# Transposed values copied as 32-bit elements, a seventh column for ScalarE in every second chunk, and another order on two engines

### Which function is being tuned?

```python
x = x + _L0_conv_ref(_ln_c(x), L0_conv_kernel)      # _L0_conv_ref(v): depthwise 3x3 conv of v, plus v
t = _to_tokens(x)                                   # one token per image point
t = t + _L0_ffn_ref(_ln_t(t), L0_ffn_W1, L0_ffn_b1, L0_ffn_W2, L0_ffn_b2)
x = _from_tokens(t, x)

def _qlinear(x, W, b):                              # q_mul: 5 exponent, 2 mantissa bits; q_acc: 5 and 10
    y = q_acc(jnp.einsum('bsk,nk->bsn', q_mul(x), q_mul(W)))
    return q_acc(y + q_mul(b))
h = jax.nn.relu(_qlinear(x, W1, b1))
y = _qlinear(h, W2, b2)
```

### Which lines change?

The transposed values are copied as 224 32-bit elements in each partition in place of 448 16-bit ones; the bytes are the same. From chunk 28 on, ScalarE normalises 7 columns of the odd chunks and 6 of the even ones, and VectorE 1 and 2. On ScalarE a step now begins with the first convolution copy, normalises in one piece, and has the other convolution copies, the square roots and the casts in another order. On VectorE the normalisation comes after the bias additions, and `scale` ahead of the set-up work `build`.

```diff
-        xt = sb("xt", [P, 2, TOK // 2], U16)
+        xt = sb("xt", [P, 2, TOK // 4], F32)
...
-            return FIRST_ACT_COLS if n < UNIT else ACT_COLS
+            return FIRST_ACT_COLS if n < UNIT else ACT_COLS + n % 2
...
-                    nc.scalar.activation(xt[:, e % 2], xt_ps[:, 0:TOK // 2].bitcast(U16),
+
+                    nc.scalar.activation(xt[:, e % 2], xt_ps[:, 0:TOK // 2].bitcast(F32),
                                          ACT.Identity).then_inc(xt_copied, 1)
...
+                    save_conv(r, c, t, 0, 1)
                     if ffn_in(t - 3):
                         cast_y(r, c - 3, 1)
                     if ffn_in(t - 1):
                         copy_xt(r, c - 1)
                     if norm_in(t + 1):
-                        normalise(r, c + 1 + LOOP, 0, ACT_COLS // 2)
-                    save_conv(r, c, t, 0, 1)
-                    if norm_in(t + 1):
-                        normalise(r, c + 1 + LOOP, ACT_COLS // 2, ACT_COLS)
+                        normalise(r, c + 1 + LOOP, 0, 3, first=True)
+                        normalise(r, c + 1 + LOOP, 3, CW, last=True)
                     if ffn_in(t - 1):
                         cast_hid(r, c - 1, 0)
+                    save_conv(r, c, t, 2, 3)
+                    if ffn_in(t + 1):
+                        root_t(r, c + 1)
                     save_conv(r, c, t, 1, 2)
                     save_conv(r, c, t, 3, C)
-                    if ffn_in(t + 1):
-                        root_t(r, c + 1)
-                    save_conv(r, c, t, 2, 3)
                     if ffn_in(t - 2):
                         cast_y(r, c - 2, 0)
+                    if ffn_in(t - 1):
+                        cast_hid(r, c - 1, 1)
                     if norm_in(t + 2):
                         root_c(r, c + 2 + LOOP)
                     if ffn_in(t - 1):
-                        cast_hid(r, c - 1, 1)
                         cast_hid(r, c - 1, 2)
...
                         negate_mean(r, c + 1 + LOOP)
-                        normalise(r, c + 1 + LOOP)
                     if ffn_in(t - 2):
                         add_bias(r, c - 2, 1)
                         add_bias(r, c - 2, 2)
+                    if norm_in(t + 1):
+                        normalise(r, c + 1 + LOOP)
...
                     if norm_in(t + 2):
                         statistics_c(r, c + 2 + LOOP)
+                    if ffn_in(t):
+                        scale(r, c)
                     for n in setups(c, t):
                         if n % 2 == 0:
                             build(n)
-                    if ffn_in(t):
-                        scale(r, c)
```

More of the change, by code:

```diff
@@ L511, in cast_y, with normalise @@
                                          ACT.Identity).then_inc(y_cast, 1)
-                def normalise(r, n, lo, hi):
+                def normalise(r, n, lo, hi, first=False, last=False):
                     b, i, cols = chunk_at(n)
-                    if lo == 0:
+                    if first:
                         wait(act, neg_done, LOOP * r + n + 1)
@@ L519, in normalise @@
                             act.wait_ge(bands_out[q], 16 * SENDS)
-                    hi = min(hi, act_cols(n))
-                    for w in range(lo, hi):
+                    for w in range(lo, min(hi, act_cols(n))):
                         op = nc.scalar.activation(images[:, b, i, :, cols.start + w], norm_place(n)[:, w, :],
@@ L524, in normalise @@
                                                   scale=rstd[:, n % 2, w:w + 1])
-                    if hi == act_cols(n):
+                    if last:
                         op.then_inc(normed[0], 1)
```

### What did one profiled run look like?

How to read it: one execution, slowest core, us unless ns; L and a number is a source line. 1 busy time by engine, 2 the same in 40 slices (tenths; PEclk the granted TensorE clock), 3 DMA queues, 4 the chain that set the end, 5 groups by cost and what they waited for, 6 DMA issues and landing times.

```text
span 3329.1 us, 78227 instructions
## 1 busy us (share of the span) xinstructions
PE 3009.6 (90%) x24902; PEld 2494.2 (75%) x24902; DVE 3208.0 (96%) x11767; ACT 3100.2 (93%) x7072; POOL 1921.5 (58%) x913
## 2 busy tenths in 40 slices
PE   5689999999999999999999999999999999999877
PEld 5677777777777777777777777777777777778744
DVE  8559999999999999999999999999999999999998
ACT  7679999999999999999999999999999999986766
POOL 0015666666666666666666666666666666666676
PEclk9999999999999999999999999999999999999966
DMA  7777777777777777777777777777777777766533
GB/s 224 212 204 213 223 226 223 223 228 223 227 224 224 223 226 226 222 227 223 225 224 224 228 222 227 221 226 222 225 228 221 228 222 227 223 202 180 159 117 100
DMA packets 277435, 713.58 MB, mean 214 GB/s; under 512 B 35001, under 2 KB 35106, under 8 KB 277026
## 3 DMA queue, kind: packets, MB, share of 16 engines
q1 hardware_dynamic: 271394, 694.12, 71.9%
q10 hardware_dynamic: 5632, 14.45, 1.3%
HBM read 539.84 MB, written 168.59 MB: 213 GB/s over the span
## 4 chain that ended last, share of the span: by engine, by line
DVE 75%; issue 12%; PE 8%; ACT 3%; DMA 2%; DVEq 1%; SPq 0%; POOLq 0%; ACTq 0%
DVE stats L650 25%; DVE xq L687 22%; DVE hid L640 13%; DVE images L699 6%; PE conv_ps L430 5%; DVE xt_ps L674 2%; DVE hid L645 2%; ACT images L522 2%; DVE rstd L678 1%; PE hid_ps L393 1%; DVE neg_mean L682 1%; PE y_ps L408 1%; DVE y L667 1%; ACT hid L501 1%; DMA band_ring<-bands 1%
## 5 line engine op out<-in xcount | busy, mean ns | idle before, releaser
L430 PE MATMUL conv_ps<-images,band_ring 112*112 112x222 f32 (+1 forms) x8928 | 1874.3, 354 | 31.5 <-DMA band_ring<-bands 31.5
L430 PEld LDWEIGHTS conv_ps<-images,band_ring 112*112 112x112 f32 x8928 | 1547.3, 177 | 178.5 <-issue 29.5
L275 POOL TENSOR_TENSOR xf<-xf,y 112x768 f32<-112x768 f32 x448 | 952.8, 2127 | 1149.2 <-DVE y L667 1149.2
L501 ACT ACTIVATE hid<-hid_ps 128x896 f16<-128x896 f32 x1344 | 1183.8, 918 | 82.0 <-PE hid_ps L393 82.0
L270 POOL TENSOR_TENSOR xf<-xf,images 112x768 f32<-112x768 f32 x448 | 981.5, 2191 | 254.3 <-ACT images L533 241.2
L522 ACT ACTIVATE images<-xn,neg_mean,rstd 112x96 f32<-112x96 f32 x2590 | 1040.6, 545 | 22.3 <-DVE neg_mean L682 17.8
L408 PEld LDWEIGHTS y_ps<-w2t,hid 128*128 128x128 f16 x10752 | 571.7, 100 | 399.0 <-ACT hid L501 208.5
L408 PE MATMUL y_ps<-w2t,hid 128*128 128x96 f16 x10752 | 671.9, 210 | 196.9 <-ACT hid L501 174.0
L687 DVE SCALAR_TENSOR_TENSOR xq<-xf,stats,xt_ps 112x96 fp8e5<-112x96 f32 x3584 | 840.8, 311 | 0.0
L393 PE MATMUL hid_ps<-xt,w1t 96*128 96x448 fp8e5 x2688 | 681.5, 363 | 22.1 <-ACT xt L493 22.1
L640 DVE TENSOR_SCALAR hid<-hid,b1q 128x896 f16<-128x896 f16 x1344 | 587.3, 466 | 14.3 <-ACT hid L501 13.9
(11 more groups left out here) (54 smaller groups left out, 753.1 us busy)
## 6 DMA issues: line engine op xcount, KB each, us to landing
band_ring<-bands SPq DMA_DIRECT2D x744, 294.0 KB, 5.3
xf<-in_x SPq DMA_DIRECT2D x462, 336.0 KB, 5.2
out<-xf SPq DMA_DIRECT2D x448, 336.0 KB, 4.0
xn<-in_x SPq DMA_DIRECT2D x434, 336.0 KB, 3.3
bands<-images ACTq DMA_DIRECT2D x16, 882.0 KB, 7.9
xf<-bands SPq DMA_DIRECT2D x24, 294.0 KB, 4.4
xf<-in_L_ffn_W SPq DMA_DIRECT2D x2, 144.0 KB, 2.8
xf<-in_L_conv_kernel SPq DMA_DIRECT2D x3, 3.4 KB
```

Of the source, the lines that this page charges most:

```text
L275: pool.tensor_tensor(res, res, y[:, e % 2], ALU.add).then_inc(summed, CW)
L430: mm = pe.matmul(dst[:, :, lo:hi], band_place(t < CONV_AT + UNIT, n)[:, PAIR * dx + i, :], images[:, m % 2, :, ch, lo + dx - 1:hi + dx - 1 ...
L501: nc.scalar.activation(hid[:, e % 2, TOK * j:TOK * (j + 1)].rearrange("p (u n) -> p u n", u=2), hid_ps[:, k, :, 0:HALF * H], ACT.Identity) ...
```

### How long did it take before?

| | before |
|---|---|
| median of 3 runs | 3327.44 us (3323.74 to 3328.04) |
| the profiled execution's own time | 3330.84 us |
| its span | 3329.1 us |
| VectorE (DVE) busy | 3208.0 us, 96% |
| ScalarE (ACT) busy | 3100.2 us, 93% |
| TensorE (PE) busy | 3009.6 us, 90% |
| GpSimd (POOL) busy | 1921.5 us, 58% |

### What happened to the run time?

Run time went down by 1.0%.

The changed kernel takes 3292.68 us (median of 5 runs, 3289.0 to 3297.15) against 3326.62 us before (median of 5). The ratio is 0.9897, with a 95% interval from 0.9886 to 0.9908: about 34 us faster. The prediction was 3306 us, between 3288 and 3330.

The account below looks back on a forecast made before the run. VectorE bounds the kernel before, ScalarE just after: steps fall from 6.93 to 6.87 us, and 0.06 us over 346 steps saves 21 us, giving 3306 us, between 3288 and 3330.

Parts of the forecast that it names:

- VectorE is the bound before the change, and the column leaves it: VectorE, busy 400.00 of 400 us, loses one 0.304 us column every second step; its mean step falls 0.15 to 6.78 us.
- ScalarE becomes the bound: After the change ScalarE has 6.85 us of work a step against VectorE's 6.78, with little idle; new step 6.87 us.
- ScalarE's sum: ScalarE's work per step after the change: 6.84 + 0.20 for the column - 0.19 for the copy = 6.85 us.
- Its added column: The seventh column on ScalarE in every second step: 0.402 us for a column, or 0.20 us a step.
- the 6.84 us that it was busy before: ScalarE's busy time in a 6.93 us step before the change, taken as its work.
- the short copy: ScalarE's copy of the transposed values halves from 448 to 224 elements, at 0.85 ns each, falling by about 0.19 us.
- what the order was worth: New order puts a convolution copy ahead of the wait for the transposition; inputs stay in time; no size given.
- The other side: Alternating load joins the engines: odd steps 7.05 us, even 6.93, mean 6.99, costing 21 us, 3348 us; slower had chance 0.14.

### Why was the prediction right in direction and range, and where its steps failed?

**The cause.** VectorE set the pace before and still sets it after. Moving one of its columns to ScalarE in every second chunk cut those steps from 6.93 to 6.69 us and left the others at 6.93 us, and that is the gain of 34 us (3326.62 to 3292.68 us). With the seventh column alone taken back, and the 32-bit copy and the new order kept, the kernel took 3328.85 us, as before. Two other parts of the change let the gain through. With the 16-bit copy put back, the kernel took 3341.1 us; ScalarE was then short of time, busy for 397.7 of 400 us, and VectorE for only 394.7. Whether ScalarE's work in all or the loop told below, in which this copy also lies, sets that time, no run takes apart. With the old order and the other two parts, it took 3323.38 us; the old order with only the first convolution copy moved to the head of ScalarE's step took 3287.89 us.

**Right: VectorE is the bound before the change, and the column leaves it.** The price was too high. The prediction took the column at 0.304 us, its group's busy time over its count; its place on the engine is 0.24 us, from one start to the next, since neighbouring instructions overlap in the record. So 0.12 us of column copies left a mean step of VectorE, where 0.15 was reckoned.

**Wrong: "ScalarE becomes the bound".** The prediction put VectorE's new step at 6.78 us, ScalarE's at 6.85 us, and the kernel's at 6.87 us. VectorE stayed busy for 399.7 to 399.9 of 400 us and the steps alternate with its columns; ScalarE had 397.1 of 400, or 6.79 us of a step of 6.84. With some 0.2 us a step taken off ScalarE (half of each convolution copy left out) the common steps stayed at 6.92 and 6.68 us. Two terms of ScalarE's sum were too large. Its added column was overpriced as VectorE's was: seven hold it for 2.51 us, 0.36 us each, and not 0.40. And the 6.84 us that it was busy before was not all work: with the 16-bit copy put back and the seventh column kept its step was 6.97 us in all, so without 0.18 us for the column, an estimate from that run, its work is 6.79 us at most. With VectorE as the bound, a step lost the 0.12 us of its column but for 0.02 us of longer bias additions and scaling. So it saved 0.10 us where 0.06 was forecast, and the gain was 34 us in place of 21. ScalarE was nonetheless close: with half of each convolution copy left out the kernel took 3279.24 us, 13 us less, mostly since the long steps and the start of the program shortened.

**Right: the short copy.** It was to save 0.19 us, from the widths and times of the other copies; from start to next start it fell from 0.428 to 0.238 us a step. The Trainium skill's page "ScalarE: Activation LUTs" (Step-by-step: what each stage is for) states 0.833 ns for each element at any function, in fp32 and bf16 alike; for 224 elements fewer that makes an estimate of 0.187 us, and this trace agrees with 0.190.

**Missed: what the order was worth.** The prediction named in passing that the first convolution copy moves ahead of the wait for the transposition, and gave it no price. It is the piece on which the gain hangs. A loop runs through two engines: ScalarE casts y, copies the transposed values, normalises and casts the first hidden values; TensorE, which waits for that cast, computes the rest of the hidden values, a convolution and the last product for y; then ScalarE casts y again. With seven columns and a convolution copy in its middle the loop takes 7.23 us, more than VectorE's step, and VectorE ends up waiting for ScalarE. With six columns it would be 0.36 us shorter, some 6.87 us by estimate, and fit in the 6.93 us of a step before. At the head of the step the same copy stands while TensorE runs its part, outside the loop. Putting that copy back amid the normalisation, with all else of the change kept, gave 3323.8 us: 31 of the 34 us were gone. That the time fell in the range is in part luck: the prediction's sum holds no term for the order, so it gives 3306 us for the old order as well, which took 3323.38 us.

**The other side.** The strongest case against was that uneven steps of seven and six columns find too little slack and lengthen, to 3348 us. With the order as changed there was enough slack: the common steps were 6.93 and 6.69 us. In the old order the uneven load did lengthen steps, and took back nearly the whole gain, though not more than that.

**The stretched bias additions.** Where a new pair of images begins, one step in 28, a bias addition of VectorE runs long and the step takes some 7.46 us. No term of the forecast held this; it is most of why the mean step is 6.84 us and not 6.81, the mean of the two common steps. The Trainium skill's page "SBUF — State Buffer" (Who interferes with whom) states that VectorE, in a mode that takes both ports, and GpSimd hold a shared pair of ports for a whole instruction, and that the one that comes second is blocked. The trace agrees: a bias addition begun amid GpSimd's addition took 0.95 us in place of 0.41, and ended 0.25 us after it. That the bias addition runs in such a mode is not shown here, and no run took GpSimd's addition away to show the cause by itself.

### What carries over to other kernels?

When an engine is full, price the work that leaves it by the spacing of starts, not by busy time over count, which was a quarter too high on VectorE here. When work moves to a second engine that is nearly full too, a sum of its work is not enough: follow the loops that go through it and back, and put work that nobody waits for at that point where that engine would wait, not amid work that another engine waits for. Try parts together as well as alone: of the three parts that counted here, a moved column, a shorter copy and one moved line, any two without the third brought 0.1% at best.

### What did the runs show of the hardware that was not expected?

An instruction that is held up, here it seems by another engine, counts as busy. With the old order kept and only the 32-bit copy and the seventh column added, VectorE was busy for 398.7 of 400 us although it lost about 0.1 us in a step of 6.93. This is its order of time, with GpSimd's, at a new pair of images:

```profile
1588.34 2.20 POOL L270 TENSOR_TENSOR xf<-xf,images 112x768 f32<-112x768 f32 x1 [1.64 <-ACT images L533]
...
1589.20 1.59 DVE L640 TENSOR_SCALAR hid<-hid,b1q 128x896 f16<-128x896 f16 x1
```

The bias addition took 1.59 us, and again ended 0.25 us after GpSimd's. In the changed kernel, over the 371 steps from the 20th to the 391st, all 15 bias additions that began amid such an addition of GpSimd ended 0.25 us after it. The 2627 scalings that began amid one were not held up: their median is 309 ns, against 307 ns where GpSimd was idle.

The durations of VectorE's records differ between profiles without the time doing so. With six columns for ScalarE throughout, a scaling has a mean of 399 ns in the record from 800 to 2400 us, in the changed kernel 311 ns; but their starts lie as far apart in both (1.789 and 1.797 us for eight).
